# 128-wide attention on one core: output projection from fp16 high and low parts, sums of squares on ScalarE, and a new order of work

## The diff under test

The output projection takes fp16 operands: the attention output and its weights are each kept as a scaled high part and a low part, and each head takes three matmuls (high x high, high x low, low x high) where it took one in fp32. ScalarE writes the high part of the attention output, a new VectorE step (o_low) the low part; the residual add now also scales. The weights are split in the stage before, eight pieces on ScalarE and eight on VectorE. ScalarE squares a block in four activations of 128 columns that also sum, and VectorE's reduction is gone. All engines get a new order with one more period at either end, and the turned blocks are counted by a semaphore for each bank instead of one for both.

```diff
+class OutWeights:
+
+
+    PAIR = 2 * D
+
+    def __init__(self, g, loaded):
+        self.flat = g.sb("xwo", [P, (XH + 2) * D])
+        self.raw = self.flat[:, self.PAIR:]
+        self.loaded, self.high_ok, self.low_ok = loaded, g.sem("xwo_high_ok"), g.sem("xwo_low_ok")
+
+    def parts(self, j):
+        return self.flat[:, j * self.PAIR:(j + 1) * self.PAIR].bitcast(F16).rearrange("p (s n) -> p s n", s=2)
+
+    def of(self, part, head):
+        return self.parts(head // 2)[:, part, D * (head % 2):D * (head % 2) + D]
+
+    def high(self, act, j):
+        if j == 0:
+            act.wait_ge(self.loaded, 64)
+        else:
+            act.wait_ge(self.low_ok, j)
+        act.activation(self.parts(j)[:, 0, :], self.raw[:, j * self.PAIR:(j + 1) * self.PAIR], ACT.Copy, scale=W_UP).then_inc(self.high_ok, 1)
+
+    def low(self, dve, j):
+        dve.wait_ge(self.high_ok, j + 1)
+        dve.scalar_tensor_tensor(self.parts(j)[:, 1, :], self.raw[:, j * self.PAIR:(j + 1) * self.PAIR], W_UP, self.parts(j)[:, 0, :],
+                                 ALU.mult, ALU.subtract).then_inc(self.low_ok, 1)
...
-        OT = sb("xOT", [P, XH, 2, S])
+        OT = sb("xOT", [P, 2, XH, 2, S], F16)
...
-        PERIODS = range(-2, NT + 1)
-        TURNS = (("Q3", 0), ("K0", 0), ("K1", 0), ("H", 2), ("P0", 0), ("Q0", 1), ("P1", 0), ("Q1", 1), ("P2", 0), ("Q2", 1), ("P3", 0))
...
+        PERIODS = range(-3, NT + 2)
+        TURNS = (("Q1", 1), ("Q2", 1), ("Q3", 1), ("K0", 1), ("P0", 0), ("K1", 1), ("P1", 0), ("P2", 0), ("H", 3), ("Q0", 2), ("P3", 0))
+        t_out = (t_out0, t_out1)
...
-            return j, j % 2
+            return j, j % 2, j // 2
...
-                act.activation(sq[:, SQI[k] % 2, :, :], p_r[k % 2][:, :, :], ACT.Square).then_inc(sq_ok, 1)
+                if n * 6 + SQI[k] >= 2:
+                    act.wait_ge(sq_ok, n * 6 + SQI[k] - 1)
+                for j in range(4):
+                    c = 4 * SQI[k] + j
+                    ins = act.activation(sq[:, SQI[k] % 2, j, :], p_r[k % 2][:, j, :], ACT.Square, accum_out=ss[:, c:c + 1])
+                ins.then_inc(sq_ok, 1)
...
-                act.activation(OT[:, 8 * (k % 2):8 * (k % 2) + 8, k // 2, :],
-                               p_o[(u + k) % 2][:, :].rearrange("p (h q) -> p h q", q=S), ACT.Copy).then_inc(o_out, 1)
+                act.activation(OT[:, 0, 8 * (k % 2):8 * (k % 2) + 8, k // 2, :],
+                               p_o[(u + k) % 2][:, :].rearrange("p (h q) -> p h q", q=S), ACT.Copy, scale=H_UP).then_inc(oh_ok, 1)
...
+                at(n - 1, pt_copy, 0)
+                at(n - 1, exps, 3)
                 at(n + 1, square, 3)
                 at(n, qk_out, "K1")
+                at(n - 1, pt_copy, 1)
+                at(n + 1, square, 4)
                 at(n, exps, 0)
-                at(n - 1, o_copy, 3)
+                at(n - 1, o_copy, 0)
...
+                _, bank, i = turn_of(what, n)
+                if i:
+                    pe.wait_ge(t_out[bank], i)
...
-                    ins = pe.matmul(p_o[u][:, 0:D], OT[:, h, :, :].rearrange("p b q -> p (b q)"), wo[:, h, :],
-                                    start=(h == 0), stop=(h == XH - 1))
+                    for sw, so in PASSES:
+                        ins = pe.matmul(p_o[u][:, 0:D], OT[:, so, h, :, :].rearrange("p b q -> p (b q)"), wo.of(sw, h),
+                                        start=(h == 0 and sw + so == 0), stop=(h == XH - 1 and so == 1))
...
-                at(n, turn_qk, "Q3")
-                at(n + 1, fill, 2)
-                at(n, turn_qk, "K0")
+                at(n - 1, pv, 2)
+                at(n, scores, 3)
+                at(n + 1, turn_qk, "Q1")
                 at(n - 1, pv, 3)
-                at(n + 1, fill, 3)
-                at(n, turn_qk, "K1")
-                at(n, scores, 0)
-                at(n, scores, 1)
+                at(n + 2, fill, 0)
                 at(n - 1, project, 0)
-                at(n + 2, turn_h)
-                at(n + 1, fill, 4)
                 at(n - 1, project, 1)
...
-                dve.tensor_reduce(ss[:, 4 * i:4 * i + 4], sq[:, i % 2, :, :], AX.X, ALU.add).then_inc(ss_ok, 1)
...
+            def o_low(n, k):
+                u = n % 2
+                heads = slice(8 * (k % 2), 8 * (k % 2) + 8)
+                dve.wait_ge(oh_ok, n * 4 + k + 1)
+                dve.scalar_tensor_tensor(OT[:, 1, heads, k // 2, :], p_o[(u + k) % 2][:, :].rearrange("p (h q) -> p h q", q=S), H_UP,
+                                         OT[:, 0, heads, k // 2, :], ALU.mult, ALU.subtract).then_inc(o_out, 1)
...
-                dve.tensor_tensor(tile_of(n), tile_of(n), p_o[u][:, 0:D], ALU.add).then_inc(x_ok, 1)
+                dve.scalar_tensor_tensor(tile_of(n), p_o[u][:, 0:D], 1.0 / (H_UP * W_UP), tile_of(n), ALU.mult, ALU.add).then_inc(x_ok, 1)
...
+                at(n, mean_square, 0)
+                at(n, rope, 3)
+                at(n - 2, normalise, 3)
+                at(n, rope, 4)
+                at(n - 1, maxes, 1)
+                at(n - 2, o_low, 0)
+                at(n, scale, 0)
+                at(n + 1, low)
+                at(n, scale, 1)
...
+                    if k % 3 == 2 and k // 3 < XH // 2:
+                        wo.high(act, k // 3)
...
+                    if k % 3 == 0 and 0 < k <= 3 * XH // 2:
+                        wo.low(dve, k // 3 - 1)
```

More of the change, by code:

```diff
@@ L856, in attention128 @@
         p_o = [ps(f"xpo{i}", [P, 512]) for i in range(2)]
[L857 to L860, removed]
-        PERIODS = range(-2, NT + 1)
-        TURNS = (("Q3", 0), ("K0", 0), ("K1", 0), ("H", 2), ("P0", 0), ("Q0", 1), ("P1", 0), ("Q1", 1), ("P2", 0), ("Q2", 1), ("P3", 0))
+        (stat_ok, var_ok, rstd_ok, hn_ok, ctx_ok, r_ok, sq_ok, rope_ok, v_out, add_ok, ms_ok, sr_ok,
+         scaled, t_ok, t_out0, t_out1, s_ok, max_ok, nb_ok, exp_ok, rc_ok, e_ok, o_ok, o_out, proj_ok, x_ok, high_ok, chigh_ok, oh_ok) = m.sems(
+            "x", "stat_ok var_ok rstd_ok hn_ok ctx_ok r_ok sq_ok rope_ok v_out add_ok ms_ok sr_ok"
+                 " scaled t_ok t_out0 t_out1 s_ok max_ok nb_ok exp_ok rc_ok e_ok o_ok o_out proj_ok x_ok high_ok chigh_ok oh_ok")
+        PERIODS = range(-3, NT + 2)
+        TURNS = (("Q1", 1), ("Q2", 1), ("Q3", 1), ("K0", 1), ("P0", 0), ("K1", 1), ("P1", 0), ("P2", 0), ("H", 3), ("Q0", 2), ("P3", 0))
+        t_out = (t_out0, t_out1)
         order = [(what, p + ahead) for p in PERIODS for what, ahead in TURNS if there(p + ahead)]
@@ L904, in _ @@
                 at(n, add, 4)
+                at(n, add, 5)
                 at(n, rms_root, 1)
+                at(n + 1, add, 0)
                 at(n + 2, root)
-                at(n, add, 5)
-                at(n + 1, add, 0)
         @block.scalar
@@ L912, in turned @@
             def turned(what, n, dst, src):
-                j, _ = turn_of(what, n)
+                j, bank, _ = turn_of(what, n)
                 act.wait_ge(t_ok, j + 1)
-                if j and order[j - 1][0] == "H":
-                    act.wait_ge(t_out, j)
-                act.activation(dst, src, ACT.Copy).then_inc(t_out, 1)
+                act.activation(dst, src, ACT.Copy).then_inc(t_out[bank], 1)
             def own(t):
@@ L923, in h_out @@
             def h_out(n):
-                u, (j, bank) = n % 2, turn_of("H", n)
+                u, (j, bank, _) = n % 2, turn_of("H", n)
                 act.wait_ge(t_ok, j + 1)
@@ L930, in qk_out @@
             def qk_out(n, what):
-                i, (_, bank) = int(what[1]), turn_of(what, n)
+                i, (_, bank, _) = int(what[1]), turn_of(what, n)
                 if what[0] == "Q":
@@ L956, in pt_copy @@
             def pt_copy(n, k):
-                _, bank = turn_of(f"P{k}", n)
+                _, bank, _ = turn_of(f"P{k}", n)
                 turned(f"P{k}", n, PT[:, k % 2, :, :], p_t[bank][:, :, :])
@@ L962, in o_copy @@
                 act.wait_ge(o_ok, n * 4 + k + 1)
-                act.activation(OT[:, 8 * (k % 2):8 * (k % 2) + 8, k // 2, :],
-                               p_o[(u + k) % 2][:, :].rearrange("p (h q) -> p h q", q=S), ACT.Copy).then_inc(o_out, 1)
+                act.activation(OT[:, 0, 8 * (k % 2):8 * (k % 2) + 8, k // 2, :],
+                               p_o[(u + k) % 2][:, :].rearrange("p (h q) -> p h q", q=S), ACT.Copy, scale=H_UP).then_inc(oh_ok, 1)
             for n in PERIODS:
-                at(n, qk_out, "K0")
-                at(n + 1, square, 2)
-                at(n - 1, o_copy, 2)
+                at(n - 1, pt_copy, 0)
+                at(n - 1, exps, 3)
                 at(n + 1, square, 3)
                 at(n, qk_out, "K1")
+                at(n - 1, pt_copy, 1)
+                at(n + 1, square, 4)
                 at(n, exps, 0)
-                at(n - 1, o_copy, 3)
+                at(n - 1, o_copy, 0)
+                at(n - 1, pt_copy, 2)
                 at(n + 2, h_out)
-                at(n + 1, square, 4)
+                at(n + 1, v_copy, 5)
+                at(n - 1, o_copy, 1)
```

(113 more changed lines are left out.)

## The computation

```python
q = _rms_norm((draft @ Wq.T).reshape(b, 64, 16, 128), q_norm_w)
kv_in = concatenate([context, draft], axis=1)          # 128 keys
k = _rms_norm((kv_in @ Wk.T).reshape(b, 128, 4, 128), k_norm_w)
v = (kv_in @ Wv.T).reshape(b, 128, 4, 128)
q, k = _rope(q, draft_pos), _rope(k, full_pos)         # k, v repeated for 16 heads
probs = softmax(einsum('bhqd,bhkd->bhqk', q, k) * SCALE)
attn = einsum('bhqk,bhkd->bhqd', probs, v)
return attn.reshape(b, 64, 16 * 128) @ Wo.T            # added to x
```

## The kernel as it stood

| what | value |
|---|---|
| time before, median of 3 runs | 976.76 us (974.58 to 977.16) |
| the profiled execution: its own time, its span | 982.76 us, 980.8 us |
| TensorE (PE) busy over the span | 825.9 us, 84% |
| VectorE (DVE) busy | 655.3 us, 67% |
| ScalarE (ACT) busy | 514.1 us, 52% |
| GpSimd (POOL) busy | 297.5 us, 30% |
| first and last output projection of the 128-wide attention | 488.3 and 677.1 us |

### Its profile

One profiled execution on the slowest core, in us unless ns is written; L12 is line 12 of the kernel. 1 busy time (PEld: TensorE's weight loads), 2 busy tenths in 40 slices (PEclk: granted clock), 3 DMA queues, 4 the chain that ended last, 5 costly groups with the idle time before them and its releaser, 6 DMA issues. The chain is left out here.

```text
span 980.8 us, 15964 instructions
## 1 busy us (share of the span) xinstructions
PE 825.9 (84%) x5491; PEld 551.3 (56%) x5498; DVE 655.3 (67%) x1420; ACT 514.1 (52%) x1353; POOL 297.5 (30%) x254
## 2 busy tenths in 40 slices
PE   2898887469994287767999999997599999999997
PEld 2676665338883265633677777785334444444443
DVE  2774677749872377649989998873545555655654
ACT  1678764328764054524666666663534454455452
POOL 1111245720001644416555455430202222222220
PEclk9999997579997599969999999998589999999999
DMA  9960001228993211000000000001063344443331
GB/s 310 395 245 2 2 24 43 79 93 284 327 328 111 66 44 44 2 0 1 1 1 1 1 1 1 1 2 51 9 159 113 112 122 123 126 115 112 112 97 43
DMA packets 35402, 90.75 MB, mean 93 GB/s; under 512 B 6406, under 2 KB 8969, under 8 KB 34826
## 3 DMA queue, kind: packets, MB, share of 16 engines
q1 hardware_dynamic: 32266, 81.63, 25.7%
q0 software_dynamic: 3072, 8.30, 2.7%
HBM read 67.71 MB, written 22.29 MB: 92 GB/s over the span
## 5 line engine op out<-in xcount | busy, mean ns | idle before, releaser
L1260 POOL TENSOR_TENSOR m1ws<-m1raw,m1ws 128x768 f16<-128x768 f32 x33 | 55.0, 1668 | 219.1 <-ACT m1raw L1263 219.1
L1570 DVE TENSOR_TENSOR m1sg<-m1sg,m1Wb 128x512 f32<-128x512 f32 x66 | 61.1, 926 | 64.0 <-ACT m1sg L1488 53.1
L1492 ACT ACTIVATE m1ap<-m1ac 128x512 f16<-128x512 f32 x66 | 41.6, 630 | 116.3 <-DVE m1ac L1576 116.3
L1530 PE MATMUL m1pg<-m1hs,m1ws 128*128 128x512 f16 x396 | 97.6, 383 | 3.7 <-PEq L60 3.7
L1530 PE MATMUL m1pu<-m1hs,m1ws 128*128 128x512 f16 x396 | 97.6, 383 | 0.0
L1541 PE MATMUL m1py<-m1ap,m1ws 128*128 128x512 f16 x396 | 96.3, 379 | 1.2 <-DVE m1ap L1582 1.2
L892 POOL TENSOR_TENSOR xqr<-xqr,xt 128x512 f32<-128x512 f32 x48 | 71.1, 1489 | 35.8 <-DVE xt L1162 35.7
L1582 DVE TENSOR_TENSOR m1ap<-m1ac,m1ap 128x512 f16<-128x512 f32 x66 | 45.7, 692 | 45.9 <-ACT m1ap L1492 45.9
L1530 PEld LDWEIGHTS m1pg<-m1hs,m1ws 128*128 128x128 f16 x396 | 39.0, 99 | 51.6 <-issue 5.8
L1626 POOL DMA_INDIRECT rows<-slots_out,slot x32 | 32.7, 1021 | 114.0 <-DMA slots_out<-m0yo 101.5
L1530 PEld LDWEIGHTS m1pu<-m1hs,m1ws 128*128 128x128 f16 x396 | 39.1, 99 | 47.7 <-issue 1.6
(11 more groups left out here) (288 smaller groups left out, 1920.2 us busy)
## 6 DMA issues: line engine op xcount, KB each, us to landing
m1Wb<-wt_dram SPq DMA_DIRECT2D x66, 256.0 KB, 3.9
m1raw<-in_m_w SPq DMA_DIRECT2D x33, 384.0 KB, 4.2
slots_in<-m0h SPq DMA_DIRECT2D x1, 8192.0 KB, 25.9
m0rg<-in_m_wgu SPq DMA_DIRECT2D x16, 512.0 KB, 5.8
m0xg<-slots_in SPq DMA_DIRECT2D x32, 256.0 KB, 4.4
slots_out<-m0yo SPq DMA_DIRECT2D x32, 256.0 KB, 3.9
m0rd<-in_m_wd SPq DMA_DIRECT2D x8, 512.0 KB, 6.1
xwo<-in_x_wo SPq DMA_DIRECT2D x1, 2048.0 KB, 11.9
```

The costliest lines, as they stand in the source:

```text
L1260: pool.tensor_tensor(ws[:, u, 1, :], raw[:, u, :], ws[:, u, 0, :], ALU.subtract).then_inc(prep_ok, 1)
L1492: act.activation(ap[:, q, 0, :], ac[:, q, :], ACT.Copy).then_inc(ah_ok, 1)
L1530: ins = pe.matmul(bank[:, :], part(ws, u, sw, c, which), hs[:, sh, c, CH * q:CH * q + CH], start=(k == 0), stop=(k == 5))
L1570: dve.tensor_tensor(sg[:, q, :], sg[:, q, :], Wb[:, u, CH * q:CH * q + CH], ALU.mult).then_inc(sw_ok, 1)
```

## Forecast, written ahead of the run

The prediction took TensorE to bound the middle of the 128-wide attention and VectorE its fill. From 976.8 us it took 14 for TensorE's tiles and 4 for the fill, and added 3 of costs: about 962 us, range 951 to 973.

## Timing with the edit

The edit saved 1.2% of the run time.

The changed kernel takes 964.96 us (961.06 to 969.28) against 976.96 us before, medians of four runs each (the time before in the table above is the median of the first three). The ratio over all runs is 0.9881 with a 95% interval of 0.9851 to 0.9911: 12.0 us faster by the medians, 8.7 to 14.6 by the interval. The profiled execution of after took 963.12 us with a span of 961.3 us. A run's time goes with TensorE's mean granted clock in it: after took 963.12 and 961.06 us at 0.927 and 0.928, but 966.81 and 969.28 at 0.918, and seven later runs of the kernel before at 0.927 or 0.928 took 974.67 to 978.02, with a median of 976.72; at an equal clock the gain is an estimated 976.72 - 962.09 = 14.6 us.

What follows compares the result with a forecast made beforehand.

Steps and rivals of the forecast that it cites:

- less work on a full TensorE: 128-wide attention: cheaper fp16 projection gains about 1.7 us a tile, 14 us over eight tiles, as long as TensorE stays full.
- TensorE bounds the middle: Middle of the 128-wide attention: TensorE busy 27.00 of 27 us, VectorE 24.20, ScalarE 16.67; TensorE still bounds after the change.
- VectorE's tile would lose about 1.3 us: Each tile: VectorE loses six reductions of 0.67 us and gains four low parts estimated at the same size.
- ScalarE would be busy for at most 24.9 us of 27: Each tile: 24 summed squares at 0.34 us add 8.2 us to ScalarE's 16.67, still below TensorE but close.
- the fill would gain 4 us: While the stage fills, VectorE bounds; some two tiles of reductions go before the first low parts come: 4 us less.
- the weight pieces in the mixture's stage and the deeper drain: Weight pieces in the stage before and the deeper drain at the end: together 3 us more.
- the kernel would end slower, near 983 us: ScalarE's bursts and the new order leave TensorE idle 2.6 us a tile, 21 us in all; chance of slower 0.09.

## Looking back

### Why the prediction was right

The kernel became 12.0 us faster (976.96 to 964.96), and the main cause is less work on a full TensorE: a tile of the 128-wide attention took 28.89 us before and takes 27.21 us now, because a quarter of a tile's output projection holds TensorE's queue for 1.31 us where it held it for 1.73. Eight tiles make 8 x 1.68 = 13.4 us. Two runs show it as the cause. With the projection alone put back to fp32 the tile took 28.89 us again and the kernel 974.27 us; with one of the three fp16 products left out the tile took 25.47 us and the kernel 950.58 us. The trace of before could give the size ahead: in the first mixture, twelve fp16 matmuls of 256 columns that start at 300.01 us hold the queue until the next group of its timeline of PE,

```profile
301.32 1.03 PE L2039 MATMUL m0py<-m0rd,m0ac 128*128 128x256 f32 x4
```

which is 1.31 us, the pace that a quarter of the projection now has.

The Trainium skill, page "FP8 and Floating Point Precision", section "TensorE Precision Notes", says that a true fp32 product takes four passes through the array. An estimate from that, three passes in place of four, is a ratio of 0.75; the trace agrees, with 1.31 / 1.73 = 0.757.

Point by point:

- That TensorE bounds the middle and VectorE and ScalarE stay below it: right. TensorE is busy for 27.00 of 27 us after, VectorE for 25.13, ScalarE for 21.20.
- That VectorE's tile would lose about 1.3 us, six reductions going and four low parts coming: the direction was right, the size too large. Over one whole tile VectorE is busy for 26.05 us before (547.93 to 576.82 us) and 25.25 after (532.59 to 559.80), 0.8 less.
- That ScalarE would be busy for at most 24.9 us of 27: it held as a bound, but the size was too large, and the sum mixed two lengths, since the 16.67 us were of 27 and a tile took 28.89. Over the same whole tiles ScalarE goes from 18.38 to 21.40 us, 3.0 more where the forecast added 8.2. Two things make the difference. A summed square paces at 0.25 us and not at the 0.34 of an exponential with its sum, so 24 of them are 6.0 us. The Trainium skill, page "ScalarE: Activation LUTs", section "What ACT_TABLE_LOAD costs", says that each operand that points to one value per partition adds about 93 ns. In the code the exponential has such a bias and the square has none; the trace agrees, with 0.34 - 0.25 = 0.09 us, though the two differ in their function too and no run sets them apart. And the six whole-block squares that go, for which the forecast took nothing off, held ScalarE for 571.88 - 571.40 = 0.48 us each, 2.9 in all, by the timeline of ACT in the kernel before:

```profile
571.40 0.59 ACT L941 ACTIVATE xsq<-xpr 128x512 f32<-128x512 f32 x1
571.88 0.60 ACT L963 ACTIVATE xOT<-xpo 128x512 f32<-128x512 f32 x1
```

- That the fill would gain 4 us, because VectorE's reductions go: the mechanism was right, the size was probably too large. Two tiles of six reductions at 0.67 us are 8 us, of which the forecast took half without saying why. With the sums of squares alone moved in the kernel before, the time fell by 1.9 us, and fill and drain together went from 17.3 to 15.5 us; the interval of that fall, 0.9 to 4.7 us, does not exclude 4.
- That the weight pieces in the mixture's stage and the deeper drain would cost 3 us: too large. From the first to the last gate and up matmul that stage took 84.2 us before, 85.7 after, and 85.4 in two runs without the pieces, so no cost of theirs can be told from scatter. Fill and drain took 14.7 us with the projection in fp32 and 15.8 after; that 1.1 us may be the low parts', but TensorE's clock stays at its lower level (1.2 GHz, granted 0.50) for some 6 to 9 us at the stage's start, longer in one execution than in another, which can make as much.
- The fill and the 3 us of costs were both put too large and have opposite signs, so it is partly luck that the sum, 962 us, came within 3 us of the measured 964.96. Inside the stage the trace shows 13.4 + 1.5 = 14.9 us; the medians show 12.0, with 8.7 to 14.6 by the interval, and runs at an equal granted clock (0.927 and 0.928) an estimated 14.6.
- That the kernel would end slower, near 983 us, if ScalarE's bursts and the new order no longer kept TensorE full: it did not come, and the squares on ScalarE alone, in the old orders, left the tile at 28.89 us. An order can cost more than that, but by another way than the one told: with the old orders and the low parts two steps too early in VectorE's order, where VectorE waits up to 1.91 us for ScalarE's high part, the kernel took 999.90 us at 30.84 us a tile; two steps later it took 971.11 us at 27.37. The new order is 6.7 us shorter in the stage than that one, most of it in fill and drain. Whether still other places in the old orders would do as well was not tried.
- Left unsaid was that the moved sums of squares are a condition of the gain. With them alone back on VectorE, that engine was all but full (26.65 of 27 us), TensorE was not (25.58), and the kernel took 983.88 us, slower than before.

### What to carry to other kernels

Find an instruction that comes once a tile and read the period from it; where an engine is busy for the whole period, what is taken from that engine's work comes off the time in full, until the next engine's busy time is reached, so both are worked out together. Here the faster product put work on the second-fullest engine, and the gain stood only because another step left it in the same change. A new instruction in a hand-written order belongs behind the moment at which its input is ready: four instructions a tile, placed two steps too early, cost 29 us. And where two executions differ in code that the change leaves alone, the granted clock of that stretch is the first thing to read.

### What the runs showed of the hardware

- A 128-column Square with a sum, without a per-partition bias, paces at 0.25 us on ScalarE, and an Exp with a sum and such a bias at 0.34 us; a 512-column Square without a sum held it for 0.48 us.
- Three fp16 products of 256 columns take 0.757 of the time of one fp32 product. The fp16 matmuls of a quarter followed each other at 1.31 / 12 = 0.109 us, though each has its own weight load, whose rows last 0.098 us: the loads are not added to the pace.
- The same work ahead of the stage took 79.2 us at a mean granted clock of 0.97 and 86.1 us at 0.89, and runs of one kernel differed by up to 8 us with the clock (961.06 us at 0.928, 969.28 at 0.918).
